# Second norm of a transformer block: one batch moved into the MLP, the attention residuals moved to VectorE

### Which function is being tuned?

```python
x = x + g_msa * (attention(...) @ w_proj + b_proj)       # residual of the attention
h = layernorm(x) * (1 + scale_mlp) + shift_mlp           # second norm, modulated
x = x + g_mlp * (gelu(h @ w1 + b1) @ w2 + b2)            # MLP, 288 -> 1152 -> 288
```

### Which lines change?

In layers 0 and 2 (one expert, `late`) the norm phase makes only the tiles of batch 0. Batch 1's eight tiles are made inside the MLP phase, two in each chunk, with one PSUM bank for the transposes in place of two and with the loops of the MLP phase unrolled. In all three layers the residual of batch 1's attention in the norm phase (gate product, addition to `x`) is made by VectorE from PSUM; before, ScalarE copied the product out of PSUM and GpSimd multiplied and added. The attention phase keeps the earlier way.

```diff
+            def project(self, pe, i):
+                if i == 0:
+                    pe.wait_ge(proj_loaded.sem, proj_loaded.at(16 * 34))
+                    pe.wait_ge(normalised.sem, normalised.at(0))
+                if i > 1:
+                    pe.wait_ge(gated.sem, gated.at(2 * i - 2))
+                for p in range(H // 2):
+                    for qh in range(2):
+                        r = 64 * qh
+                        mm = pe.matmul(self.ps[2 * (i % 2) + qh][:, 0:C], self.mem.oT[r:r + 64, p, i * P:i * P + P],
+                                       self.mem.wp[r:r + 64, p, :], start=p == 0, stop=p == H // 2 - 1)
+                mm.then_inc(mm_done.sem, 2)
...
+            def residual(self, dve, i):
+                for qh in range(2):
+                    n = 2 * i + qh
+                    tile = TB * self.b + TB // 2 * qh + i
+                    dve.wait_ge(mm_done.sem, mm_done.at(2 * i + 2))
+                    dve.tensor_tensor(self.y[:, qh, :], self.ps[2 * (i % 2) + qh][:, 0:C],
+                                      gate_b[:, self.l, 0, self.b, :], ALU.mult).then_inc(gated.sem, 1)
+                    dve.wait_ge(gated.sem, gated.at(n + 1))
+                    dve.tensor_tensor(x[:, tile, :], x[:, tile, :], self.y[:, qh, :], ALU.add).then_inc(added.sem, 1)
+                    dve.wait_ge(added.sem, added.at(n + 1))
+                    dve.bn_stats(stats[:, tile, :], x[:, tile, :]).then_inc(stats_taken.sem, 1)
...
+            late = experts == 1
+            ahead = TB if late else NT
...
                         def _(pool):
                             pool.memset(xn[:, :, 2 * P + RS:XN], 1.0).then_inc(pool_done.sem, 1)
                             pool.memset(w2r[:, NF, :], 0.0).then_inc(pool_done.sem, 1)
-                            for n in range(TB):
-                                proj.add(pool, n)
...
-                            for t in range(NT):
+                            for t in range(ahead):
                                 turn(pe, t, t % 2)
                                 if t == 1:
-                                    mem.spread_last(pe, pp[3][:, :])
-                                if t == 2:
-                                    pe.wait_ge(normalised.sem, normalised.at(0))
+                                    mem.spread_last(pe, proj.ps[3][:, :])
                                 if 2 <= t < 2 + TB // 2:
-                                    for p in range(H // 2):
-                                        proj.product(pe, H // 2 * (t - 2) + p)
+                                    proj.project(pe, t - 2)
...
-                                for t in range(TB * b, TB * b + TB):
+                                for t in range(TB * b, min(ahead, TB * b + TB)):
                                     modulate(act, t, b, t % 2)
-                                    if 2 <= t < 2 + TB // 2:
-                                        proj.copy(act, t - 2)
...
-                            for t in range(NT):
+                            for t in range(ahead):
                                 split(dve, t, t % 2)
                                 if t + 2 < TB or TB <= t < NT - 2:
                                     normalise(dve, t + 2, t + 2, t % 2)
-                                if 3 <= t < 3 + TB // 2:
-                                    proj.stats(dve, 2 * (t - 3))
-                                    proj.stats(dve, 2 * (t - 3) + 1)
+                                if 2 <= t < 2 + TB // 2:
+                                    proj.residual(dve, t - 2)
                                 if t == TB - 1:
                                     dve.wait_ge(stats_taken.sem, stats_taken.at(TB))
                                     deviations(dve, None, (TB, NT), TB, 1)
-                                    normalise(dve, TB, TB, 0)
-                                    normalise(dve, TB + 1, TB + 1, 1)
+                                    if not late:
+                                        normalise(dve, TB, TB, 0)
+                                        normalise(dve, TB + 1, TB + 1, 1)
...
                             def _(pe):
                                 pe.wait_ge(w_step.sem, w_step.at(SPLIT_STEPS))
+                                if late:
+                                    up(pe, 0, 0)
+                                    pe.wait_ge(pool_done.sem, pool_done.at(1))
+                                    tile(pe, turn, TB)
+                                    for c in range(1, NCH):
+                                        if 2 * c >= TB:
+                                            pe.wait_ge(split_done.sem, split_done.at(2 * c + 2))
+                                        up(pe, c, c % 2)
+                                        tile(pe, turn, TB + 2 * c - 1)
+                                        down(pe, c - 1, (c - 1) % 2)
+                                        tile(pe, turn, TB + 2 * c)
+                                    down(pe, NCH - 1, 1)
+                                    return
...
                                 act.preload_act_table(ACT.Gelu_apprx_tanh)
+                                if late:
+                                    for c in range(NCH):
+                                        gelu(act, c, 0)
+                                        tile(act, modulate, TB + 2 * c - 1)
+                                        tile(act, modulate, TB + 2 * c)
+                                    return
...
                                 split_w1(dve)
                                 split_w2(dve)
+                                if late:
+                                    tile(dve, normalise, TB)
+                                    tile(dve, normalise, TB + 1)
+                                    split_g(dve, 0, 0)
+                                    tile(dve, split, TB)
+                                    tile(dve, normalise, TB + 2)
+                                    for c in range(1, NCH):
+                                        split_g(dve, c, c % 2)
+                                        tile(dve, split, TB + 2 * c - 1)
+                                        tile(dve, normalise, TB + 2 * c + 1)
+                                        residual(dve, c - 1, (c - 1) // (NCH // B), (c - 1) % 2)
+                                        tile(dve, split, TB + 2 * c)
+                                        tile(dve, normalise, TB + 2 * c + 2)
+                                    residual(dve, NCH - 1, B - 1, 1)
+                                    return
```

More of the change, by code:

```diff
@@ L912, in build, with __init__ @@
         class Projection:
-            def __init__(self, l, b, mem, y, ps, free):
-                self.l, self.b, self.mem, self.y, self.ps, self.free = l, b, mem, y, ps, free
+            def __init__(self, l, b, mem, y, ps):
+                self.l, self.b, self.mem, self.y, self.ps = l, b, mem, y, ps
+            def project(self, pe, i):
[10 more added lines that the diff above has]
+                mm.then_inc(mm_done.sem, 2)
             def product(self, pe, n):
@@ L922, in product @@
                 if i > 1 and p == 0:
-                    pe.wait_ge(proj_copied.sem, proj_copied.at(self.free[i]))
+                    pe.wait_ge(proj_copied.sem, proj_copied.at(2 if i == 2 else 5))
                 for qh in range(2):
@@ L946, in stats, with passed @@
                 dve.wait_ge(added.sem, added.at(n + 1))
-                dve.bn_stats(stats[:, self.tile(n), :], x[:, self.tile(n), :]).then_inc(stats_taken.sem, 1)
+                dve.bn_stats(stats[:, self.tile(n), :], x[:, self.tile(n), :])
             def moved(self):
-                for s in (mm_done, gated, added, proj_copied, stats_taken):
+                for s in (mm_done, gated, added, proj_copied):
+                    s.passed(TB)
+            def residual(self, dve, i):
[9 more added lines that the diff above has]
+                    dve.bn_stats(stats[:, tile, :], x[:, tile, :]).then_inc(stats_taken.sem, 1)
+            def passed(self):
+                for s in (mm_done, gated, added, stats_taken):
                     s.passed(TB)
@@ L1232, in attention_phase @@
                     proj = Projection(l, b - 1, mem, lambda n: pr[:, 1 + n // 4, n % 4, 0:C],
-                                      [(col_ps[1], col_ps[2]), (o_ps, col_ps[0]), (col_ps[1], col_ps[2]), (o_ps, col_ps[1])], (0, 0, 2, 5))
+                                      [(col_ps[1], col_ps[2]), (o_ps, col_ps[0]), (col_ps[1], col_ps[2]), (o_ps, col_ps[1])])
                     UNITS = TB // 2 * PAIRS
@@ L1485, in load_down, with stages, cols @@
                         sp.dma_start(w2r[r:r + 1, NF, :], w["fc2_b"][l][ex]).then_inc(w2_loaded.sem, 16)
+                def stages(ctx2, xn, m, turn_ps):
+                    return norm_stages(
+                        ctx2, l, 2, xn, m, turn_ps, lambda t, k: hh[:, :, cols(t)], lambda t, k: hl[:, :, cols(t)],
+                        lambda t, k: h3[:, cols(t)], False)
```

(43 more changed lines are left out.)

### Where does the old version spend its time?

The page is one execution under the profiler, slowest core; times in us unless marked ns, Lnnn a source line. Parts: engine busy times, 40 slices in busy tenths (PEclk is TensorE's granted clock), DMA queues, the critical chain, the costliest instruction groups (busy, mean ns, idle before and its releaser), DMA issues. The chain is left out here.

```text
span 2949.7 us, 50911 instructions
## 1 busy us (share of the span) xinstructions
PE 2558.3 (87%) x18996; PEld 1719.3 (58%) x18996; DVE 1977.5 (67%) x3749; ACT 1314.9 (45%) x2694; POOL 380.3 (13%) x836
## 2 busy tenths in 40 slices
PE   6888779989986987998998498989895898899688
PEld 3467653355335965335433398989895333633388
DVE  1567669938957546984895655454557895789564
ACT  1000047865873123786587321111114587478521
POOL 0556400012001000001100100000001001200200
PEclk9778788999997998999999699999998799999889
DMA  4200000000010000000001011010000000000100
GB/s 144 56 1 1 1 9 6 17 9 2 14 39 19 0 20 7 8 15 8 2 16 37 19 41 41 1 41 0 1 0 27 2 17 13 1 6 17 49 1 32
DMA packets 46449, 54.40 MB, mean 18 GB/s; under 512 B 22057, under 2 KB 36539, under 8 KB 45968
## 3 DMA queue, kind: packets, MB, share of 16 engines
q1 hardware_dynamic: 46258, 51.83, 6.2%
HBM read 47.93 MB, written 2.70 MB: 17 GB/s over the span
## 5 line engine op out<-in xcount | busy, mean ns | idle before, releaser
L1368 DVE TENSOR_REDUCE mx<-row_ps 128x2 f32<-128x1024 f32 x768 | 918.6, 1221 | 85.5 <-PE row_ps L1261 81.1
L1349 ACT ACTIVATE pr<-cps 128x512 f32<-128x512 f32 x1536 | 824.1, 601 | 153.7 <-PE cps L1282 131.6
L1282 PE MATMUL cps<-qs,ks 56*128 56x512 f32 x1536 | 504.9, 486 | 9.1 <-ACT pr L1349 2.9
L1296 PE MATMUL o_ps<-pr,val 128*32 128x256 f32 (+1 forms) x5760 | 484.8, 412 | 0.0
L1261 PE MATMUL row_ps<-ks,qs 54*128 54x512 f32 x1536 | 454.9, 476 | 30.3 <-DVE mx L1368 22.9
L1282 PEld LDWEIGHTS cps<-qs,ks 56*128 56x128 f32 x1536 | 209.8, 189 | 344.8 <-ACT pr L1349 272.9
L1596 ACT ACTIVATE oT<-up 128x512 f32<-128x512 f32 (+1 forms) x240 | 133.1, 555 | 555.9 <-PE up L850 544.1
L848 PE MATMUL up<-hh,w1h 128*128 (+1 forms) x864 | 250.1, 289 | 66.1 <-DVE w L774 66.1
L1296 PEld LDWEIGHTS o_ps<-pr,val 128*32 128x32 f32 x5760 | 116.5, 108 | 245.5 <-issue 155.7
L1619 PE MATMUL dn<-w2h,gh 128*128 128x288 f32 x864 | 255.4, 296 | 0.0
L1620 PE MATMUL dn<-w2l,gh 128*128 128x288 f32 x864 | 255.0, 295 | 0.0
(11 more groups left out here) (268 smaller groups left out, 3709.6 us busy)
## 6 DMA issues: line engine op xcount, KB each, us to landing
inv_b<-inv_d SPq DMA_DIRECT2D x168, 64.0 KB, 2.0
w2r<-in_fc_w SPq DMA_DIRECT2D x6, 1296.0 KB
w1r<-in_fc_w SPq DMA_DIRECT2D x12, 576.0 KB
wa<-in_ada_w SPq DMA_DIRECT2D x6, 864.0 KB
wv<-in_rot_W SPq DMA_DIRECT2D x3, 1536.0 KB
sums<-o_sb SPq DMA_DIRECT2D x168, 2.0 KB, 1.8
wqr<-in_qkv_w SPq DMA_DIRECT2D x6, 432.0 KB
w1r<-in_fc_w SPq DMA_DIRECT2D x18, 144.0 KB
```

The source lines that it names most:

```text
L1282: pe.matmul(col_ps[n % 3][:, :], ks[r:r + KA, p, kt * P:kt * P + P], qs[r:r + KA, p, qh * 512:qh * 512 + 512], start=True, stop=True).then ...
L1296: mm = pe.matmul(o_ps[32 * j:32 * j + 32, cols], val[:, kt, 2 * p + j % 2, :], pr[:, c % 3, j, cols], start=kt == 0, stop=part == 1 and kt ...
L1349: act.activation(pr[:, c % 3, e, :], col_ps[n % 3][:, :], ACT.Exp).then_inc(col_free.sem, 1)
L1368: dve.tensor_reduce(mx[:, p % 2, :, t, half], row_ps[half][:, :, :], AX_X, ALU.max).then_inc(rowmax.sem, 1)
```

### How fast was the old version?

| what | value |
|---|---|
| time, median of 3 runs | 2951.12 us (2950.6 to 2963.55) |
| profiled execution, own time | 2951.46 us |
| profiled execution, span | 2949.7 us |
| TensorE busy | 2558.3 us (87%) |
| VectorE busy | 1977.5 us (67%) |
| ScalarE busy | 1314.9 us (45%) |
| GpSimd busy | 380.3 us (13%) |
| mean granted TensorE clock | 0.904 |

### What happened to the run time?

Faster: a run takes 1.1% less time than it did.

The changed kernel takes 2923.5 us in the median of 3 runs (2918.12 to 2925.64), against 2951.12 us before: ratio 0.9886, 95% interval 0.9856 to 0.9916, so 27.6 us or 1.1% less, with 25 to 42 us in the interval. The profiled execution is the fastest of the three (2918.12 us, span 2916.3 us), while that of before was a median one (span 2949.7 us). The two traces therefore differ by 33.4 us, of which a few us belong to the draw.

What follows compares the result with a forecast made beforehand. The prediction took VectorE to set the pace in the norm phase, with TensorE busy without a gap in layer 2's MLP. Its terms were 37 - 9 - 6 = 22 us less, 2929 us, range 2917 to 2940.

Steps and rivals of the forecast that it cites:

- The forecast had 37 us: Layers 0 and 2, before the MLP: weight splits and MLP start 18.5 us sooner each, 37 us for both.
- VectorE's share: Tiles inside the MLP: about 2 us a tile, 4 us in a 15 us chunk with 7 us free; no TensorE wait.
- the way to a slower kernel: MLP: late GELU splits and unrolled stream cost 2 x 20 us more, cancelling the gain, about 2955 us; slower 0.04.
- The price of the transposes: MLP, layers 0 and 2: TensorE's 24 transposes a layer cost 3.4 to 7 us, taken as 4.5, 9 in all.
- I estimate 2 us more a layer, 6 us: Norm phase, batch 0 part, all three layers: residuals on VectorE in place of two statistics cost 2 us a layer.

### Why was the prediction right, and where it failed?

**The main cause: a serial stretch of VectorE is gone.** The kernel became 27.6 us faster (ratio 0.9886) because batch 1's norm no longer stands between the norm phase and the weight splits of the MLP in layers 0 and 2. From the reciprocal that ends its statistics to the first weight cast of the MLP it took 18.72 us in each of the two layers, and takes 0.75 us now: 35.9 us. With this norm alone moved, and ScalarE and GpSimd still making the residuals, the kernel took 2931.25 us against 2955.6 us before (ratio 0.9916). The forecast had 37 us; this step was right.

**The tiles come back inside the MLP without a wait.** The forecast put VectorE's share at 4 us a chunk of 15 us and expected TensorE to wait for nothing. In the changed kernel VectorE is busy for 14.83 of 20 us while it makes the tiles and for 10.50 us behind them, and TensorE for 20.00 of 20 us in both stretches. This step was right, and with it the way to a slower kernel, late GELU splits plus a costly unrolled stream, was rightly held unlikely: the loops unrolled alone moved the time by a factor of 1.001 (0.9999 to 1.0021).

**The price of the transposes was put too high.** The forecast took 4.5 us a layer, 9 us in all, out of a range of 3.4 to 7. At full clock an MLP chunk took 15.01 us without tiles, 15.68 us with two, and 16.33 us when each transpose was made twice. That is 0.33 us a tile or 0.11 us a transpose, 2.7 us a layer, below the stated range. The range came from a busy time of 0.29 us each at half clock, halved for full clock; TensorE waited between the tiles there, and the busy time of a set was no measure of what it displaces in a full queue. The MLP of layer 2 grew by 3.5 us, of which some 0.8 us are a later rise of the clock; the one of layer 0 grew by 2.1 us. In the kernel with the norm alone moved layer 0 took 5.0 us more, but 1.9 us of that lie behind the last product of the MLP, where no tile is made.

**The step that failed: "I estimate 2 us more a layer, 6 us" for the residuals on VectorE.** The part of the norm phase that makes batch 0's tiles beside the projection became shorter, by 1.3, 2.9 and 0.5 us in the three layers. With the residuals moved alone the kernel took 2953.26 us against 2955.6 us (0.9983 to 1.0008), so the move is free or a little better, and not 6 us dearer. Two things were missed. First, the forecast took VectorE for the engine that sets the pace here. In the rounds that also carry the projection TensorE is full and comes again every 4.56 us, in both kernels. Timeline of TensorE, kernel before:

```profile
2774.06 0.55 PE L816 MATMUL tm<-ident,xm 128*128 128x128 f32 x3
2774.53 4.15 PE L926 MATMUL pp<-w2r,oT 64*128 64x288 f32 x32
2778.62 0.55 PE L816 MATMUL tm<-ident,xm 128*128 128x128 f32 x3
```

and kernel after:

```profile
2756.38 0.55 PE L816 MATMUL tm<-ident,xm 128*128 128x128 f32 x3
2756.86 4.15 PE L926 MATMUL pp<-w2r,oT 64*128 64x288 f32 x32
2760.94 0.55 PE L816 MATMUL tm<-ident,xm 128*128 128x128 f32 x3
```

ScalarE waits for TensorE in each round (timeline of ScalarE, kernel before):

```profile
2774.17 0.71 ACT L934 ACTIVATE yp<-pp 128x288 f32<-128x288 f32 x2 [2.81 <-PE pp L926]
2774.77 1.16 ACT L824 ACTIVATE mm<-tm,modc 128x128 f32<-128x128 f32 x3
2778.73 0.71 ACT L934 ACTIVATE yp<-pp 128x288 f32<-128x288 f32 x2 [2.80 <-PE pp L926]
2779.33 1.16 ACT L824 ACTIVATE mm<-tm,modc 128x128 f32<-128x128 f32 x3
```

and in the kernel after:

```profile
2756.97 1.16 ACT L824 ACTIVATE mm<-tm,modc 128x128 f32<-128x128 f32 x3 [3.40 <-PE tm L816]
2761.53 1.16 ACT L824 ACTIVATE mm<-tm,modc 128x128 f32<-128x128 f32 x3 [3.40 <-PE tm L816]
```

Second, what fits into 4.56 us changed more than was reckoned. With GpSimd at work beside it, VectorE's split of a tile was slow in every round of the kernel before:

```profile
2776.40 0.82 DVE L834 CAST h<-mm 98x128 fp32r<-98x128 f32 x1
2777.25 1.04 DVE L836 TENSOR_TENSOR hl<-mm,hh 128x256 fp32r<-128x256 f32 x1
```

In the changed kernel the same two take 0.22 and 0.42 us. The forecast had seen only the first cast of the split, 0.52 against 0.29 us; the three instructions together give back 1.5 us a round. Residual and statistics of two tiles take 2.7 us (2751.94 to 2754.65), not the 3.4 us that was taken from the residual in the MLP, and they replace 0.8 us of statistics. So VectorE just fits: its round is full to within some hundredths of a us. That this is GpSimd's doing was shown with products that nobody reads given to GpSimd in the changed kernel: additions went from 0.46 to 0.96 us, VectorE no longer fitted (rounds of 5.8 to 6.4 us), and the second reciprocal came 4.5 us later behind the last projection in each of the three layers.

The gain lies behind the last projection. From its release to the second reciprocal of layer 2 the kernel before took 7.37 us (2783.29 to 2790.66). There ScalarE first copied the product and then modulated, 1.8 us, and VectorE's split, slowed beside GpSimd, took 2.6 us (timelines of VectorE and GpSimd, kernel before):

```profile
2785.08 0.52 DVE L833 CAST hh<-mm 128x256 fp32r<-128x256 f32 x1 [0.49 <-ACT mm L824]
...
2786.36 1.03 DVE L836 TENSOR_TENSOR hl<-mm,hh 128x256 fp32r<-128x256 f32 x1
...
2787.72 0.82 DVE L947 BATCH_NORM_STATS2 stats<-x 128x6 f32<-128x288 f32 x2
```

```profile
2786.32 0.79 POOL L943 TENSOR_TENSOR x<-x,yp 128x288 f32<-128x288 f32 x1
```

GpSimd's last addition ended 0.6 us before these statistics began, so it was the slow split and not the addition itself that held them up. The changed kernel takes 6.12 us (2765.62 to 2771.74), with 2.7 us for residual and statistics and 1.2 us for the same split. This 1.25 us is the difference of the two batch 0 parts wherever both had the clock alike (38.38 against 37.13 us, 36.68 against 35.44 us), 3.7 us over three layers; the other 0.9 us of the 4.6 is clock.

Which instructions were slowed agrees with the Trainium skill, "SBUF — State Buffer", section "Who interferes with whom": a VectorE instruction with two inputs in SBUF (beside a GpSimd instruction that reads SBUF), and a cast, copy or tensor-scalar in a two-port mode, needs a port pair that it shares with GpSimd, and is fully blocked while GpSimd holds it. In the run with GpSimd kept busy additions and subtractions of two SBUF operands up to doubled and a tensor-scalar went from 0.41 to 0.84 us, while the product whose first operand lies in PSUM stayed at 0.44 us. Whether VectorE was fully blocked or only slowed, no run here parts.

In sum the forecast was 37 - 9 - 6 = 22 us less. By the measured terms it is 35.9 - 5.4 + 3.7 = 34 us less at equal clock, by the two traces 33.4 us, by the medians 27.6 us with 25 to 42 us in the interval. The time of 2923.5 us lay in the stated range because the largest term was right. The two smaller ones both erred to the same side, by 13 us together. The terms lie 12 us from the forecast gain and the medians only 6 us; that is luck, as no run shows a cause for the difference but the spread of the executions.

### What carries over to other kernels?

A phase in which the busiest engine of the next phase nearly stands still was worth its whole length here, because its work could be strung into that next phase, where the other engines had room. What it cost was what landed on the full engine, 0.33 us for each tile of 2.3 us. Before an engine is given more work in a loop, find which engine sets that loop's period: work that fits in the period was free here, but a few tenths more would not have fitted. Taking GpSimd out of a stretch can pay for the work that VectorE takes over: its own instructions got shorter here, a split by 1.5 us.

### What did the runs show of the hardware?

The batch 0 part of the norm has two usual lengths 1.7 us apart, in the kernel before and in its unrolled form 38.4 and 36.7 us. Busy time by stretch in the kernel before, layer 0 and then layer 2, each at the end of the wait for the reciprocal of 3.36 us and in the first projection behind it:

```profile
878.00:880.00 2.00, 0.10 (x1) 0.11 (x2) 1.92 (x9) 0.00 (x0) 0.00 (x0) 0.50 0.00 0
882.00:888.00 6.00, 6.00 (x35) 4.10 (x33) 1.83 (x6) 0.53 (x2) 0.04 (x1) 0.67 0.00 0
...
2762.00:2764.00 2.00, 0.60 (x3) 0.48 (x3) 1.92 (x7) 0.00 (x0) 0.00 (x0) 0.50 0.01 4
2766.00:2772.00 6.00, 6.00 (x47) 4.38 (x45) 1.99 (x6) 1.75 (x5) 1.82 (x3) 0.94 0.00 0
```

The clock had fallen to 0.50 (1.2 GHz) while TensorE had only a few transposes. With the projection it came back, but in layer 0 later than in layer 2: 0.67 against 0.94 of 2.4 GHz in the stretch, 35 matmuls against 47. Which of the two happens differs from layer to layer and run to run, and moves a part by more than the whole effect of the residuals on it (1.25 us).

The start of an MLP, behind the weight splits without a matmul, has the same spread. Layer 2, about 11 us behind the first weight cast, kernel before and then kernel after:

```profile
2820.00:2822.00 2.00, 2.00 (x14) 2.00 (x13) 2.00 (x1) 0.60 (x1) 0.00 (x0) 0.68 0.00 0
```

```profile
2783.00:2785.00 2.00, 2.00 (x11) 2.00 (x11) 2.00 (x1) 0.60 (x1) 0.00 (x0) 0.50 0.04 8
```

The clock came back about 2 us later in the kernel after. Over the profiles, the stretch from the first weight cast to the last product took 130.2 to 130.9 us without tiles and 133.0 to 134.0 us with them, so the clock at its start is worth up to 1 us.

The untouched stretches moved more still: the attention of layer 2 took 538.06 to 545.37 us over the profiles. A term of one or two us is therefore read from a cut of the trace at equal clock, and not from the total.
